# An expert stage over 71 tiles instead of 72, with three tiles in the last group

### What does this kernel compute?

```python
def _L0_ffn_ref(x, router_w, expert_fc, expert_proj):
    logits = jnp.einsum('btd,ed->bte', x, router_w)
    probs = jax.nn.softmax(logits, axis=-1)
    expert_ids = jnp.argmax(probs, axis=-1)
    mask = jax.nn.one_hot(expert_ids, E, dtype=x.dtype)
    h = jnp.einsum('btd,edh->ebth', x, expert_fc)
    h = jnp.square(jax.nn.relu(h))
    out_e = jnp.einsum('ebth,edh->ebtd', h, expert_proj)
    output = jnp.einsum('ebtd,bte->btd', out_e, mask)
    return output
...
    h = _layernorm(x, axis=-1) * (1 + cb) + sb
    x = x + gb * _L0_ffn_ref(h, L0_ffn_router_w, L0_ffn_expert_fc, L0_ffn_expert_proj)
    return x
```

### What was edited?

The stage goes over 71 tiles. The last group has three: `tiles_in(last, n)` gives the tiles of a group, and all engines but SyncE go by it (SyncE still loads four tiles for the last group). The last pair of the last group has one tile, so its gated multiply and add cover one tile, its scatter is one, and the final wait is for one scatter less. On GpSimd the last turn is taken out of the loop, which has eight turns now.

```diff
+        def tiles_in(last, n):
+
+            return range(RING - 1 if last and n == 1 else RING)
...
             for n in range(4):
-                sp.wait_ge(s_eyout[n], 2 * 16 * (SORTED // RING // 2))
+                sp.wait_ge(s_eyout[n], 2 * 16 * (SORTED // RING // 2) - (16 if n == 3 else 0))
...
-            def groups():
+            def groups(last):
...
-                        for t in range(2):
+                        for t in range(min(2, len(tiles_in(last, n)) - 2 * pair)):
                             pool.indirect_dma_start(
...
-            with pool.Fori(0, SORTED // RING // 2):
-                groups()
+            with pool.Fori(0, SORTED // RING // 2 - 1):
+                groups(False)
+            groups(True)
...
             def groups(g2, last):
                 for n in range(2):
                     g = 2 * g2 + n
-                    for r in range(RING):
+                    for r in tiles_in(last, n):
                         act.wait_ge(s_fc, RING * g + r + 1)
...
-            def fetch(g, n):
-
-                for r in range(RING):
+            def fetch(g, n, last=False):
+
+                for r in tiles_in(last, n):
                     tile = RING * g + r
...
                     if not (last and n == 1):
-                        fetch(g + 1, 1 - n)
+                        fetch(g + 1, 1 - n, last)
                     dve.wait_ge(s_sr[n], RING * 16 * (g2 + 1))
                     for pair in range(2):
-                        result, tiles = expert_y[:, 2 * n + pair, :, :], slice(2 * pair, 2 * pair + 2)
+                        count = min(2, len(tiles_in(last, n)) - 2 * pair)
+                        result, tiles = expert_y[:, 2 * n + pair, 0:count, :], slice(2 * pair, 2 * pair + count)
                         dve.wait_ge(s_pj, 2 * g + pair + 1)
-                        dve.tensor_tensor(result, y[:, pair, 0:2 * D].rearrange("p (t d) -> p t d", d=D),
+                        dve.tensor_tensor(result, y[:, pair, 0:count * D].rearrange("p (t d) -> p t d", d=D),
                                           sorted_r[:, n, tiles, 1, :], ALU.mult).then_inc(s_gated, 1)
...
                     pe.wait_ge(s_sxTsb, g + 1)
-                    for r in range(RING):
+                    for r in tiles_in(last_two, n):
                         pe.wait_ge(s_tw, RING * g + r + 1)
...
-                    for r in range(RING):
+                    for r in tiles_in(last_two, n):
                         pe.wait_ge(s_asq if r % 2 else s_sq, RING // 2 * g + r // 2 + 1)
...
-                        if r % 2:
+                        if r % 2 or r == len(tiles_in(last_two, n)) - 1:
                             last.then_inc(s_pj, 1)
```

### What does the profiler show before the change?

One profiled execution on the slowest core, in us unless ns is written; L12 is line 12 of the kernel. 1 busy time (PEld: TensorE's weight loads), 2 busy tenths in 40 slices (PEclk: granted clock), 3 DMA queues, 4 the chain that ended last, 5 costly groups with the idle time before them and its releaser, 6 DMA issues.

```text
span 1002.8 us, 25116 instructions
## 1 busy us (share of the span) xinstructions
PE 735.0 (73%) x9124; PEld 624.0 (62%) x9124; DVE 891.0 (89%) x1370; ACT 671.2 (67%) x944; POOL 698.8 (70%) x305
## 2 busy tenths in 40 slices
PE   5378658677877786678877866887676760999995
PEld 2266556566567665565766655666556640999995
DVE  3799999999999999999999999999999934577773
ACT  7868677976797589758876887688646230455543
POOL 1177778676977797779868985897699353366764
PEclk9579989986987799979778998798798875999998
DMA  2401220141124112410441143114201854444542
GB/s 70 170 22 41 89 64 22 32 161 51 54 70 167 43 51 77 174 38 33 103 148 38 42 137 105 46 37 150 88 28 50 213 173 146 129 134 137 146 129 63
DMA packets 77438, 92.11 MB, mean 92 GB/s; under 512 B 8016, under 2 KB 62624, under 8 KB 77344
## 3 DMA queue, kind: packets, MB, share of 16 engines
q1 hardware_dynamic: 70944, 73.38, 24.3%
q0 software_dynamic: 6400, 17.34, 4.8%
HBM read 65.74 MB, written 20.76 MB: 86 GB/s over the span
## 4 chain that ended last, share of the span: by engine, by line
DVE 47%; PE 21%; issue 14%; ACT 12%; SPq 3%; DVEq 1%; DMA 1%; ACTq 0%; POOL 0%; POOLq 0%
DVE h L1201 36%; PE drive L1570 5%; PE y L1583 5%; ACT decay L712 3%; PE y L1509 3%; DVE late_w L1005 3%; PE side L1364 1%; DVE du_parts L1062 1%; ACT h L736 1%; DVE e_dt L1038 1%; PE side L1434 1%; SPq L504 1%; DVE stat L994 1%; PE side L1457 1%; DVE zs L1091 1%
## 5 line engine op out<-in xcount | busy, mean ns | idle before, releaser
L646 POOL TENSOR_TENSOR h<-h,c_rep 128x2048 f32<-128x2048 f32 x125 | 510.5, 4087 | 178.9 <-DVE h L1201 66.2
L1201 DVE TENSOR_TENSOR_SCAN h<-decay,drive 128x512 f32<-128x512 f32 x512 | 579.4, 1196 | 7.2 <-PE drive L1490 5.5
L712 ACT ACTIVATE decay<-dt,a_neg 128x1024 f32<-128x1024 bf16 x254 | 276.9, 1144 | 67.2 <-DVE h L1201 67.0
L1509 PE MATMUL y<-ident_f,h 128*128 128x128 f32 x2048 | 305.1, 313 | 6.4 <-POOL h L646 5.3
L1509 PEld LDWEIGHTS y<-ident_f,h 128*128 128x128 f32 x2048 | 281.0, 165 | 17.3 <-POOL h L646 9.6
L1490 PE MATMUL drive<-late_w,duT 64*128 64x64 bf16 x4096 | 105.7, 198 | 154.9 <-DVE h L1201 147.7
L1490 PEld LDWEIGHTS drive<-late_w,duT 64*128 64x128 bf16 x4096 | 78.8, 99 | 193.7 <-DVE h L1201 155.6
L662 POOL DMA_INDIRECT out<-h2T,ids x72 | 87.4, 1214 | 65.8 <-DVE h2T L1301 49.4
L942 ACT ACTIVATE u<-drive 128x512 f32<-128x512 f32 x72 | 42.7, 593 | 63.7 <-PE drive L1570 63.0
L581 POOL DMA_INDIRECT sorted_d<-h,slot_i x56 | 66.5, 1187 | 10.6 <-issue 10.3
L1570 PE MATMUL drive<-decay,c_rep 128*128 128x128 f32 x576 | 69.1, 279 | 0.7 <-ACT decay L933 0.7
(11 more groups left out here) (175 smaller groups left out, 890.2 us busy)
## 6 DMA issues: line engine op xcount, KB each, us to landing
c_rep<-c_rows_d SPq DMA_DIRECT2D x64, 512.0 KB, 7.9
decay<-sorted_d SPq DMA_DIRECT2D x72, 128.0 KB
decay<-sorted_d SPq DMA_DIRECT2D x72, 64.5 KB, 1.9
x_sb<-x_in SPq DMA_DIRECT2D x9, 512.0 KB, 4.0
x<-x_in SPq DMA_DIRECT2D x8, 512.0 KB, 6.0
h<-x SPq DMA_DIRECT2D x7, 512.0 KB, 3.6
h<-mod_rows_d SPq DMA_DIRECT2D x14, 256.0 KB, 12.7
late_w<-w_fc_in SPq DMA_DIRECT2D x8, 256.0 KB, 5.7
```

Source lines behind the costliest of these rows:

```text
L646: pool.tensor_tensor(hk, hk, c_rep[:, pair, :, :], ALU.mult).then_inc(s_hc, 1)
L712: last = act.activation(decay[:, DECAY_SLOT[k], s, :], dt[:, half, :], ACT.Exp, scale=a_neg[:, half, 2 * pair + s:2 * pair + s + 1])
L1201: last = dve.tensor_tensor_scan(h[:, k % H_RING, s, t0], decay[:, DECAY_SLOT[k], s, t0], pairs[:, :, s], 0.0, ALU.mult, ALU.add)
L1509: last = pe.matmul(y[:, b, q * P:(q + 1) * P], h[:, k % H_RING, s, t0:t0 + P], ident_f[:, :], start=first and q == 0, stop=final and q == ...
```

### How long did it take before?

| | before |
|---|---|
| runs | 1003.85, 1003.87, 1006.42 us, median 1003.87 |
| profiled execution, its own time | 1004.57 us |
| span of its trace | 1002.8 us |
| expert stage in that trace: first scatter to the end of the last | 864.1 to 996.52 us |
| granted TensorE clock, 860 to 980 us | 1.00 |
| busy in 920 to 950 us: PE / DVE / ACT / POOL | 30.00 / 22.36 / 15.51 / 20.34 us |

### Did it help?

The edit hardly moved the run time (-0.27%).

| | before | after |
|---|---|---|
| runs, us | 1003.85 to 1009.4, median 1004.96 (20 runs) | 1000.6 to 1006.7, median 1003.92 (20 runs) |
| ratio of after to before | | 0.9973, 95% interval 0.9963 to 0.9983 |
| profiled execution, its own time, us | 1004.57 | 1000.6 |
| span of its trace, us | 1002.8 | 998.8 |
| granted TensorE clock, 890 to 950 us | 1.00 | 1.00 |

A forecast was written before the change was run, and what follows sets the result against it. The prediction took TensorE to bound the expert stage, but GpSimd's row of scatters to decide the end. An earlier start, 0.9 us, and one scatter fewer, 1.27 us, gave 2.2 us less: 1001.7 us expected, between 1000.7 and 1003.6.

The forecast's parts named there:

- The sum: End of the kernel: 0.9 us from an earlier scatter start plus 1.27 us from one scatter fewer, 2.2 us or 0.22%.
- an earlier first scatter of the last group: GpSimd, last group: its first scatter at about 990.8 us instead of 991.73, as TensorE's first product ends 0.9 us earlier.
- three scatters instead of four: GpSimd, last group: three scatters follow the earlier start instead of four, 1.27 us less.
- What GpSimd hides of the shorter matmuls and copies: Last group: the other 1.5 us of the matmuls and copies fall into waits that GpSimd hides.
- The matmuls alone: TensorE, last group: a quarter of 3.58 us saved in the first product and as much in the second, 1.8 us together.
- VectorE's saved weight copy: One copy of four, about 0.8 us: earlier gated adds of the group before, so GpSimd starts at about 985.3 us.
- The way to the other side: GpSimd leaving its loop costs over about 1.4 us idle plus some 2 us: saving gone, about 1004.5 us; slower: chance 0.05.

### Why was the prediction right: the scatters set the end?

**The main cause.** The change gains 0.27% because GpSimd issues the scatters one at a time, 1.27 us apart, and this row was the last thing to end. Measured from the start of the first product of the group before the last (a point ahead of everything that the change touches) to the end of the last scatter (the distance, in what follows), the traces show 19.66 us before and 17.50 us after. The 2.16 us are one scatter less, 1.27, and a first scatter of the last group that starts 0.89 earlier. With 71 tiles computed but the 72nd scatter put back it was 18.76 us, so the scatter alone is 1.26 us. With all 72 tiles computed, GpSimd's last turn out of its loop and only that scatter left out it was 18.76 us too, against 19.74 us for the same kernel with it. The shorter products and copies without the scatter's removal thus gave less than half of the gain, and the scatter's removal gave 0.98 us with no shorter product at all.

**The sum.** The prediction gave 2.2 us: 0.9 from an earlier first scatter of the last group and 1.27 from three scatters instead of four. The trace shows 2.16 us. The first scatter of the last group came 14.87 us behind the start of that product before and 13.98 after, 0.89 us earlier, and the three then ran at 1.27 us. The whole row, from the first scatter of the group before on, began 0.68 us earlier (8.60 us behind that product's start instead of 9.28), where 0.8 was forecast; this took nothing away, as the last group's first scatter still waited for its add. What GpSimd hides of the shorter matmuls and copies was put at 1.5 us; by the prediction's own terms it is 1.8 + 0.8 - 0.9 = 1.7 us. The expected time of 1001.7 us was 2.2 us under the 1003.87 then known for before; the timed ratio, 0.9973 (0.9963 to 0.9983), means 2.7 us (1.7 to 3.7) and holds 2.2. The time itself was met less well: the median after, 1003.92 us, lies 0.3 us above the upper end of the forecast range, 1003.6. The median before had moved up as well, by 1.09 us, from the 1003.87 of the three runs then known to 1004.96 in 20 runs. It is the difference between the kernels that was forecast well.

**What hid the rest.** The matmuls alone were expected to fall by 1.8 us, of which the end was to see half. That held (0.89 us), and the runs show how little TensorE gives by itself: with seven scatters and four weight copies, the kernel with full products took 18.76 us over the distance and the one with the products of 71 tiles 18.64 us, 0.12 us less, and a scatter that took 1.11 us in the one and 0.96 in the other is enough to make that difference. The shorter products only pay once the row of scatters is out of their way. In the changed kernel the last add is done at 989.04 us and its scatter starts at 991.66.

**The part of the weight copy.** The prediction took VectorE's saved weight copy as a help, 0.8 us at the start of the row, with TensorE's earlier product carrying the 0.9 us; its sum has no term for the copy. With the copy alone put back into the changed kernel, the distance grew from 17.50 to 18.64 us: 1.14 us where 0.5 was expected of that run. The first four scatters then run past the moment at which the last group's add is ready, so the row and not TensorE sets the start of the last three. Of the 1.14 us, 0.95 is the row's later start; the first scatter also took 1.47 us instead of 0.97, and the 0.29 us that GpSimd had waited ahead of the last group's first scatter took up part of the two. Without the longer scatter the loss would be 0.66 us by these rows (an estimate, 0.95 - 0.29), near the 0.5; that the copy made the scatter longer is not shown. There was some luck in this: with a first scatter of 1.47 us the changed kernel too would have lost about 0.2 us (an estimate, 0.50 - 0.29), and the prediction gave no reason why it should stay at 0.97.

The gain needs both, the copy and the shorter product. Without the saved copy the row is late, as the run with the copy put back shows; without the shorter product the add for which the last group's first scatter waits would be late, as it ends 14.09 us behind the start of the distance before and 13.21 after. No run has the saved copy with full products, so this second half is read from the rows and not tried.

**The way to the other side.** The prediction named one: leaving GpSimd's loop could delay the row, if it cost more than the 1.4 us or so for which GpSimd would sit idle there. With only GpSimd's last turn taken out of its loop, the first scatter behind the loop started 0.78 us after its add, as against 0.77 us inside the loop before; the engine sat idle there in any case (2.22 us before, 1.45 us in this kernel). In the changed kernel it was idle for only 0.73 us, half of what was forecast, and the scatter still started 0.77 us after its add; its start was not delayed. The Trainium skill, "Runtime: NRT & Kernel Launch", section "Instruction fetch mechanics", says that a taken branch to instructions outside those held makes an engine wait for their fetch. No run here shows such a wait at the end of this loop. The timed ratio of the kernel with only the loop changed was 1.0012 (1.0001 to 1.0024); its trace does not say where such a cost would lie, and this stays open.

**Reading the records.** The chain of waits leads through TensorE's last product and VectorE's last add to the scatters, and gives GpSimd's last stretch little weight. These are its last lines in the kernel before (start and duration in us):

```profile
988.18 3.59 PE y L1583 x32
...
991.79 0.44 DVE h2T L1298
...
992.25 0.44 DVE h2T L1301
...
992.73 0.28 issue
993.00 0.73 POOL out L662
```

It ties the scatter at 993.00 to the add that ends at 992.67. In program order this scatter is the second of the first pair and waits for nothing: it follows the one before it by 1.27 us, as the free ones do. Whoever follows this chain sizes the gain by TensorE, 1.8 us, and gets the cause wrong. A scatter row also ends when the issue is done, not when the rows have landed: before, the last ones landed 2.2 us after their issue began. This agrees with the Trainium skill, "Perfetto Trace Analysis", section "DMA Instruction — SWDGE (GPSIMD)", by which the row ends with the last descriptor written. What follows the last scatter was 6.2 to 6.3 us in all six traces, and so no part of the gain.

### What carries over to other kernels?

At the end of a kernel, look for the engine whose instructions stand at their closest spacing up to the last one; work taken from the engines that feed it is worth only what it moves the start of that row, and work taken from the row itself counts in full or nearly so (a scatter of 1.27 us was worth 1.26 us in one kernel and 0.98 in another here). Count instructions in program order before believing which wait released one. And where executions spread by more than the effect, compare distances in the traces from a point ahead of the change: here the same unchanged instructions began anywhere from 975.13 to 979.22 us.

### What was not expected of the hardware?

An indirect scatter's issue has no fixed duration: at the same place, the first scatter of the last two groups, it took 0.97 us before, 0.97 and 1.03 us in the two kernels with three weight copies for the last group, and 1.46 to 1.49 us in the three kernels that had GpSimd's last turn out of the loop and four weight copies. The difference of 0.5 us is a quarter of the whole gain. No weight copy was running on VectorE during any of the six. Leaving the loop is not needed for it: inside the loop of the kernel before, the first scatter of a group took 1.46 us at 971.26 us and 0.97 at 978.57. Its cause was not tried and stays open.
